# Gated experts on one core: the shared down weights loaded ahead of the second token half, and another order of VectorE's and ScalarE's first steps

**Trace summary.** One profiled execution on the slowest core, in us unless ns is written; L12 is line 12 of the kernel. 1 busy time (PEld: TensorE's weight loads), 2 busy tenths in 40 slices (PEclk: granted clock), 3 DMA queues, 4 the chain that ended last, 5 costly groups with the idle time before them and its releaser, 6 DMA issues.

```text
span 156.5 us, 2311 instructions
## 1 busy us (share of the span) xinstructions
PE 152.4 (97%) x673; PEld 123.7 (79%) x673; DVE 99.6 (64%) x161; ACT 109.1 (70%) x204; POOL 75.8 (48%) x77
## 2 busy tenths in 40 slices
PE   8999899999999999999999999999999999999993
PEld 3867588888888888888888888888888888888873
DVE  0686777766666666666666666656665666666692
ACT  4867867877577757785877667766777677755541
POOL 1538782556455463548255825473547355660000
PEclk9999999999999999999999999999999999999999
DMA  4866006002300150005000600060000000000006
GB/s 158 204 184 201 0 0 205 0 2 93 111 0 0 34 171 0 0 5 196 0 0 0 201 0 0 0 191 10 0 0 2 0 0 0 0 0 4 0 0 134
DMA packets 12726, 8.24 MB, mean 53 GB/s; under 512 B 5040, under 2 KB 10672, under 8 KB 12720
## 3 DMA queue, kind: packets, MB, share of 16 engines
q1 hardware_dynamic: 12144, 7.64, 17.0%
q10 hardware_dynamic: 576, 0.52, 1.0%
HBM read 7.64 MB, written 0.52 MB: 52 GB/s over the span
## 4 chain that ended last, share of the span: by engine, by line
PE 88%; DVE 3%; SPq 2%; DMA 2%; ACT 1%; issue 1%; DVEq 0%
PE y_ps L515 10%; PE y_ps L510 10%; PE y_ps L512 10%; PE u_ps L618 9%; PE u_ps L616 9%; PE g_ps L613 9%; PE g_ps L611 9%; PE g_ps L612 9%; PE u_ps L617 9%; DMA w_raw<-in_L_cond_Sd 2%; SPq L181 2%; DVE h_ps L421 2%; DVE h_lo L426 1%; ACT h_hi L341 1%; SPq L173 1%
## 5 line engine op out<-in xcount | busy, mean ns | idle before, releaser
L421 DVE TENSOR_TENSOR h_ps<-silu,u_ps 128x512 f32<-128x512 f32 x71 | 49.4, 696 | 48.3 <-PE u_ps L618 44.8
L341 ACT ACTIVATE h_hi<-h_ps 128x512 fp32r<-128x512 f32 x71 | 42.6, 600 | 39.7 <-DVE h_ps L421 39.7
L247 POOL TENSOR_TENSOR w_lo<-w_raw,w_hi 128x384 fp32r<-128x384 f32 x32 | 32.4, 1014 | 39.9 <-ACT w_hi L331 39.9
L426 DVE TENSOR_TENSOR h_lo<-h_ps,h_hi 128x512 fp32r<-128x512 f32 x71 | 48.5, 683 | 0.1
L336 ACT ACTIVATE silu<-g_ps 128x512 f32<-128x512 f32 x72 | 42.9, 597 | 0.1
L252 POOL TENSOR_TENSOR xs_lo<-xs,xs_hi 128x512 fp32r<-128x512 f32 x16 | 20.6, 1290 | 16.8 <-ACT xs_hi L327 16.8
L515 PE MATMUL y_ps<-h_lo,w_hi 128*128 128x512 f32 x71 | 27.9, 393 | 0.7 <-DVE h_lo L426 0.7
L510 PE MATMUL y_ps<-h_hi,w_lo 128*128 128x512 f32 x71 | 27.7, 391 | 0.1
L512 PE MATMUL y_ps<-h_hi,w_hi 128*128 128x512 f32 x71 | 27.7, 390 | 0.0
L616 PE MATMUL u_ps<-xs_hi,w_hi 128*128 128x512 f32 x64 | 24.9, 390 | 0.0
L618 PE MATMUL u_ps<-xs_hi,w_lo 128*128 128x512 f32 x64 | 24.9, 390 | 0.0
(11 more groups left out here) (81 smaller groups left out, 116.9 us busy)
## 6 DMA issues: line engine op xcount, KB each, us to landing
w_raw<-in_L_cond_Wg SPq DMA_DIRECT2D x8, 256.0 KB, 2.7
w_raw<-in_L_cond_Wu SPq DMA_DIRECT2D x8, 256.0 KB, 3.0
w_raw<-in_L_cond_Wd SPq DMA_DIRECT2D x8, 256.0 KB, 3.8
w_raw<-in_L_cond_Sg ACTq DMA_DIRECT2D x2, 128.0 KB, 2.9
x_nat<-in_x SPq DMA_DIRECT2D x2, 128.0 KB, 2.7
x_blk<-in_x SPq DMA_DIRECT2D x4, 64.0 KB, 2.8
w_raw<-in_L_cond_Sd SPq DMA_DIRECT2D x1, 256.0 KB, 3.7
out<-y_blk SPq DMA_DIRECT2D x4, 64.0 KB, 2.2
```

Source lines behind the costliest of these rows:

```text
L341: act.activation(h_hi[k % HB][:, :], h_ps[k % BANKS][:, :], ACT.Copy)\
L421: dve.tensor_tensor((to or h_ps[k % BANKS])[:, :], silu[k % BANKS][:, :], u_ps[k % BANKS][:, :], ALU.mult).then_inc(hidden_done, 1)
L426: dve.tensor_tensor(h_lo[k % HB][:, :], h_ps[k % BANKS][:, :], f32(h_hi[k % HB][:, :]), ALU.subtract).then_inc(h_lo_done, 1)
```

**Starting point.**

| what | before |
| --- | --- |
| device time, median of 3 | 157.9 us (157.49 to 157.99) |
| the profiled execution's own time; its span | 157.76 us; 156.5 us |
| TensorE matmul busy | 152.4 us (97%) |
| ScalarE, VectorE, GpSimd busy | 70%, 64%, 48% |
| granted TensorE clock, all 40 slices | 0.9 or more of full speed |
| TensorE's share of the chain that ended last | 88% |
| silu times up (L421), low part of h (L426), each | 696 ns, 683 ns |
| silu (L336), high part of h (L341), each | 597 ns, 600 ns |
| GpSimd's low part of 128x512 (L252), each | 1290 ns |

**Reference program.**

```python
E, B, S, D, F = 8, 8, 128, 128, 512      # all float32
g = einsum('bsd,edf->ebsf', x, Wg); u = einsum('bsd,edf->ebsf', x, Wu)
expert = einsum('be,ebsd->bsd', gates, einsum('ebsf,efd->ebsd', silu(g) * u, Wd))
shared = (silu(x @ Sg) * (x @ Su)) @ Sd
out = x + (1 - sg) * expert + sg * shared
```

**Change tried.**

`Sd` is loaded ahead of the four block loads. VectorE takes the high part of `Sd` before the first product, computes products 0 and 1 back to back, and turns the second half only then; products 2 and 3 also stand together, ahead of the low parts 2 and 3. ScalarE takes the high parts of h 0 and 1 ahead of that of the second half, and silu 2 and 3 back to back. The low part of the second half goes from VectorE to GpSimd, and the matmul that reads it becomes the third of its gate group.

```diff
@@ -115,6 +115,7 @@
         x_hi_done = [sem(f"x_hi_done{i}") for i in range(3)]
         first_gate_hi = sem("first_gate_hi")
         x_lo_done = sem("x_lo_done")
+        second_x_lo = sem("second_x_lo")
         x_t_done = sem("x_t_done")
         x1_turned = sem("x1_turned")
         first_act_hi = sem("first_act_hi")
@@ -175,12 +176,12 @@
             load_tokens(0)
             load_tokens(1)
             load_slices(sp, UP, Su, 0)
+            sp.dma_start(w_raw[0][:, DOWN, :, :], in_rows(Sd)).then_inc(first_down_loaded, DMA)
             for c in range(P // BLK):
 
                 of = x_view[1][:, :, c * BLK:(c + 1) * BLK].rearrange("(s j) q d -> j q s d", j=BLK)
                 sp.dma_start(x_blk[c * BLK:(c + 1) * BLK, :].rearrange("j (q s d) -> j q s d", q=NQ, d=BLK), of)\
                   .then_inc(second_x_loaded, DMA)
-            sp.dma_start(w_raw[0][:, DOWN, :, :], in_rows(Sd)).then_inc(first_down_loaded, DMA)
 
             def load_expert(r, buf):
                 sp.dma_start(w_raw[buf][:, GATE, :, :], in_slices(Wg[r])).then_inc(w_loaded[buf], DMA)
@@ -236,6 +237,9 @@
             pool.wait_ge(first_dve_hi, 2)
             first_lo(DOWN, 0, 1)
             first_lo(DOWN, 1, 4)
+            pool.wait_ge(x_hi_done[2], 1)
+            pool.tensor_tensor(x_lo[:, 1, :], x_t[:, 1, :], f32(x_hi[:, 1, :]), ALU.subtract)\
+                .then_inc(second_x_lo, 1)
 
             def scale(e, h):
                 c = coef[:, e - 1, h * HBATCH:(h + 1) * HBATCH]
@@ -361,10 +365,16 @@
 
             for k in range(BANKS):
                 silu_of(k, k)
-            second_x_hi()
             hidden_hi(0, 0)
             hidden_hi(1, 1)
-            for k in range(BANKS, UNITS):
+            second_x_hi()
+            silu_of(2, 2)
+            silu_of(3, 3)
+            split_next(2, 1, 0, 1, FIRST_PREPARE)
+            hidden_hi(2, 2)
+            hidden_hi(3, 3)
+            split_next(3, 1, 0, 1, FIRST_PREPARE)
+            for k in range(4, UNITS):
                 silu_of(k, k)
                 split_next(k, 1, 0, 1, FIRST_PREPARE)
                 hidden_hi(k, k)
@@ -409,8 +419,8 @@
             first_x_lo(2)
             dve.wait_ge(first_w_loaded[UP][1], DMA)
             first_hi(UP, 2, 4)
-            dve.wait_ge(second_x_loaded, DMA * (P // BLK))
-            dve.transpose(x_t[:, 1, :], x_blk[:, :]).then_inc(x1_turned, 1)
+            dve.wait_ge(first_down_loaded, DMA)
+            first_hi(DOWN, 0, 4)
 
             def hidden(n, k, first=False, to=None):
                 dve.wait_ge(silu_done, n + 1)
@@ -445,19 +455,18 @@
 
             dve.wait_ge(x_t_done, len(PIECES))
             hidden(0, 0, first=True)
-            dve.wait_ge(first_down_loaded, DMA)
-            first_hi(DOWN, 0, 4)
             hidden(1, 1, first=True)
+            dve.wait_ge(second_x_loaded, DMA * (P // BLK))
+            dve.transpose(x_t[:, 1, :], x_blk[:, :]).then_inc(x1_turned, 1)
             hidden_lo(0, 0)
             hidden_lo(1, 1)
-            dve.wait_ge(x_hi_done[2], 1)
-            dve.tensor_tensor(x_lo[:, 1, :], x_t[:, 1, :], f32(x_hi[:, 1, :]), ALU.subtract)\
-               .then_inc(x_lo_done, 1)
             hidden(2, 2)
+            hidden(3, 3)
             factors()
             hidden_lo(2, 2)
-            hidden(3, 3)
-            for k in range(4, UNITS):
+            hidden_lo(3, 3)
+            hidden(4, 4)
+            for k in range(5, UNITS):
                 hidden(k, k)
                 hidden_lo(k - 1, k - 1)
             for k in range(UNITS):
@@ -564,13 +573,14 @@
                 g = g_ps[k % BANKS]
                 if k == NF:
                     pe.wait_ge(x_hi_done[2], 1)
-                    pe.wait_ge(x_lo_done, len(PIECES) + 1)
                 pe.wait_ge(silu_done, k - BANKS + 1)
                 pe.wait_ge(first_act_hi, 1)
                 pe.matmul(g[:, :], w_hi[0][:, GATE, f, :], x_hi[:, h, :], start=True, stop=False)
-                pe.matmul(g[:, :], w_hi[0][:, GATE, f, :], x_lo[:, h, :], start=False, stop=False)
                 pe.wait_ge(first_pool_lo, 1)
-                pe.matmul(g[:, :], w_lo[0][:, GATE, f, :], x_hi[:, h, :], start=False, stop=True)\
+                pe.matmul(g[:, :], w_lo[0][:, GATE, f, :], x_hi[:, h, :], start=False, stop=False)
+                if k == NF:
+                    pe.wait_ge(second_x_lo, 1)
+                pe.matmul(g[:, :], w_hi[0][:, GATE, f, :], x_lo[:, h, :], start=False, stop=True)\
                   .then_inc(gate_done, 1)
 
             def first_up(k):
```

**Effect.** New time over old: 0.9947, so faster.

The kernel after takes 156.87 us (median of 8 runs, 156.60 to 157.38) against 157.88 us before (8 runs, 157.49 to 157.99). The ratio, which is taken over all the runs and is not that of the two medians, is 0.9947, with a 95% interval of 0.9931 to 0.9962. So the gain is 1.0 us by the medians and 0.84 us by the ratio (0.60 to 1.09). The forecast was 156.6 us, a gain of 1.35: the time is near, but the gain is smaller than forecast, and that difference is clear of the noise.

A forecast was written before the change was run, and what follows sets the result against it. TensorE bounds the kernel at a matmul every 0.227 us, with 1.6 us of holes to win. The first routed expert starts near 19.9 instead of 21.27, so 157.9 minus 1.35 is 156.55; predicted 156.6 us, range 156.2 to 157.3.

The forecast's parts named there:

- The bound: TensorE starts a matmul every 0.227 us; only the shared expert has holes, 1.6 us, all that can be won.
- the late down weights as the cause of the large hole: VectorE waits for down weights until 8.65 us; lateness passes through product 1 to product 4, which waits 1.15 us.
- low part 0: On VectorE from 9.4 to 10.1 us; its TensorE matmul, due at 9.93, loses about 0.25 us, a hole that stays.
- Low part 3, now ahead of product 4: In VectorE's list: ready near 14.1 us for a matmul due at 15.6, so the large hole at 16.83 goes.
- The term that was mis-sized: the start: Shared expert stretch taken from 8.79 us; first routed expert near 19.9 instead of 21.27, a gain of 1.35 us.
- The rival for the slower side: Blocks land at 10.7 us, the turn blocks VectorE, TensorE waits until about 12.1; about 158.4 us, chance of slower 0.04.

**Why the direction and most of the size were right, and which steps failed.**

**The bound held.** The forecast read TensorE's pace of a start every 0.227 us, counted 1.60 us of holes (time above that pace) in the shared expert, between the up matmuls of unit 2 and the first routed expert, and took that as all that could be won. In the kernel before, the kernel after and every variant run, the span less the start of the first routed expert was 135.2 us, so the whole effect lay ahead of it and reached the end. The largest hole, 0.87 us, was that of low part 3 at 16.83 us, behind product 4. (Product k and low part k are VectorE's two items for unit k.)

**The main cause of the gain is the pairing of units 2 and 3 on both engines.** Silu 2 and 3 stand back to back on ScalarE, products 2 and 3 on VectorE, and their low parts follow ahead of product 4. The kernel before with this alone took 156.97 us, ratio 0.9944 (0.9927 to 0.9960), against 156.87 us and 0.9947 (0.9931 to 0.9962) for the whole change. Before, the two small steps for the factors and low part 2 stood between products 2 and 3 on VectorE, so that product 3 started at 13.65 us, 2.1 us after product 2. Its high part and silu 4, which stand behind it on ScalarE, and product 4, which waits for silu 4, were late with it. With the pairing product 3 starts at 11.74 us and product 4 at 14.38 instead of 15.49, low part 3 is done ahead of product 4, and the hole of 0.87 us is gone. From there on the alternation of the two engines gives a product every 1.85 us in both kernels (before at 15.49, 17.34 and 19.19 us), faster than TensorE's nine matmuls of a unit (9 x 0.227 = 2.04 us), so it was never too slow, only late, and a shift made once lasts. Both engines had to be paired, by an estimate from the rows, as no run paired one alone: silu 3 stood on ScalarE behind the high part of h 2 and ended at 13.35 us, so product 3, freed on VectorE alone, would have come 0.3 us earlier and not 1.9. The same bound holds for moving only the factors away.

**The step that failed: the late down weights as the cause of the large hole.** The forecast said that their load, which opened the chain of waits, handed its lateness on through product 1 to product 4 and low part 3. In the trace before, that chain of waits is there. But with the order alone changed and the load left late, product 2 was as late as before (11.49 us against 11.55), and product 4 still came at 14.92 instead of 15.49: the large hole was gone, and the kernel took 157.48 us, ratio 0.9982 (0.9967 to 0.9998), with a new hole of 0.52 us at low part 0, because in the new order the first products stand behind the down weights. And in the trace in which product 1 came 0.29 us earlier and only low part 3 was moved, product 3 came 0.09 us earlier, since the factors and low part 2 stood ahead of it. With only the load moved forward the kernel took 158.0 us, ratio 1.0010 (0.9996 to 1.0023), and the hole was still 0.78 us; that run alone would not decide it, as product 1 was late there too (9.27 us), now behind the blocks and TensorE. The load mends only what the order breaks. The sum came out as well as it did since it followed the lists item by item, with everything changed at once.

The forecast also misread when that load was issued: at 4.94 us, where its 3.68 us begin, and not at about 4.3. With the change it was issued at 2.13 us and there by 6.18, against 6.5 forecast; nothing hung on it.

**"Low part 3, now ahead of product 4" was half of the reason.** The forecast closed the large hole with that place in the list. With that move alone the hole went one unit on, from 16.83 to 18.70 us, 0.77 us long, and the time was 157.65 us, ratio 0.9992 (0.9979 to 1.0004). The product has to come earlier too.

**The term that was mis-sized: the start, and with it the gain.** The start is that of the up matmuls of unit 2 on TensorE. The forecast gain was 1.35 us; the medians differ by 1.01, and the ratio gives 0.84. In the single traces the first routed expert started at 20.50 us and not near 19.9, 0.77 us earlier than before. Of the holes 1.21 us went (1.60 to 0.39), 0.14 less than the 1.35 forecast; low part 0 lost 0.22 us, as forecast (0.25), but low part 2, behind the factors, lost 0.1 that was not in the sum. The rest of what is missing in the trace, 0.44 us, is the start. The forecast took the 8.79 us of the one trace before for the start of the stretch in both kernels, and in the trace after it was 9.23. Two more warm-up matmuls in both showed what that means. The kernel before started 0.95 us later but reached its first routed expert only 0.26 us later, since its holes took up the rest; the kernel after started 0.56 us later and got there 0.55 us later. So the gain depends on the start. From a start at 8.79 us the kernel after would reach the routed experts 1.2 us ahead (an estimate, 1.60 - 0.39, if its holes stayed the same), and from starts near 9.75 us it was 0.48 us ahead. The median of 1.0 us lies between. How the starts are spread over the untraced runs is not known, so that the start explains the whole shortfall is likely and not shown.

**The rival for the slower side did not come up.** It wanted the blocks of the second token half 4 us later, at 10.7 us; with the load ahead of them and the turn in its old place, VectorE began the turn at 7.44 us instead of 6.70, and the kernel after asks for them only at 9.15.

**The low part of the second half on GpSimd** took 1.31 us from 10.60 to 11.91, ahead of its reader at 12.66, as forecast (1.29). But with it back on VectorE the holes were 0.36 us against 0.39, and the kernel took 157.27 us, ratio 0.9961 (0.9943 to 0.9979), an interval that overlaps that of the whole change. The move gains nothing by the holes, as the small steps for the factors take up most of the difference: in both kernels they ended with an instruction of GpSimd, and low part 2 began 0.27 to 0.28 us after its end.

**What stays open.** The start varied from 8.79 to 9.61 us among single traces of the seven kernels with the old number of warm-up matmuls. The four with the load behind the blocks started at 8.79 to 9.18 us, the three with it ahead at 9.23 to 9.61. That may be chance with so few traces, or a small cost of the early load; no run tells the two apart. With the delay put into both, the starts were 9.74 and 9.79 us. The time left for the early load, the late turn and the move to GpSimd together, beyond the pairing, is also open: the intervals of the two ratios overlap almost wholly. So is how the gain is shared between the pairing on ScalarE and that on VectorE, beyond the estimate above. And with the load behind the blocks the down weights let VectorE go on at 8.65 us in the trace before and at 8.07 with the order alone changed, and were there without a wait by 8.24 and 8.37 in two others; no run says why.

**What to carry to other kernels.**

When two engines hand a tile back and forth, compare their period with the bound engine's before looking for a late input. If the period is the shorter (here 1.85 us against 2.04), the waits come from something that stood in the way once. Look for it in the lists (here 1.5 us of other work between two products). Here one pair of items done back to back on both engines took it out of the way, while moving the single item that was waited for only moved the hole to the next round. Holes of the bound engine also soak up a late start (0.69 of 0.95 us here), so the gain of closing them can be smaller on the median than in the one trace it is counted from. A late input at the head of the chain of waits is a suspect: price it by the items that would in fact move.

**What the runs showed of the hardware that was not expected.**

**A small VectorE instruction ended with a GpSimd instruction.** The first of the two small steps for the factors, over 128x8 elements, lasted 0.28 to 0.66 us in eight of the nine traces, and in all eight it ended 0.03 to 0.04 us after the end of GpSimd's low part of the next expert's weights, whenever it had begun (before at 12.81 and 12.78 us, after at 13.03 and 12.99). In the ninth, the kernel before with low part 3 moved, it began 0.08 us ahead of GpSimd's instruction and lasted 0.16 us, and then the second step lasted 0.96 us instead of 0.28 and ended 0.13 us after GpSimd's. The program has no wait between these steps and that instruction. What holds them is not shown, as no run moved GpSimd's instruction by itself; products and low parts of 128x512 ran beside it at nearly their usual length.

**TensorE's early matmuls change their pace at another moment in each trace, and the start follows it.** Lines of TensorE's timeline, first of the kernel before, then of the kernel after, then of the kernel before with only the load moved:

```profile
3.46 0.38 PE L522 MATMUL y_ps<-ident,x_nat 128*128 128x128 f32 x2
```

```profile
3.61 0.66 PE L531 MATMUL y_ps<-ident,x_nat 128*128 128x128 f32 x2
...
5.30 0.42 PE L553 MATMUL g_ps<-x_hi,w_lo 128*128 128x256 f32 x2
5.55 0.40 PE L549 MATMUL g_ps<-x_hi,w_hi 128*128 128x256 f32 x2
```

```profile
5.25 0.63 PE L544 MATMUL g_ps<-x_hi,w_lo 128*128 128x256 f32 x2
5.68 0.63 PE L540 MATMUL g_ps<-x_hi,w_hi 128*128 128x256 f32 x2
```

Two transposes take 0.38 us before and 0.66 us after. At the same time of the trace, two matmuls of 256 columns take 0.25 us from start to start in the kernel after (5.30 to 5.55) and 0.43 us with only the load moved (5.25 to 5.68, and again to 6.11). In that trace, and in the one of the kernel after with the low part back on VectorE, the slow pace lasted until about 6 us, and those had the latest starts of the seven (9.61 and 9.58 us). The warm-up matmuls ahead of all this had run without a gap since 0.78 us in every kernel. The two paces fit the two levels of the clock: the two added warm-up matmuls of the last experiments lengthen their group from 2.93 to 3.78 us in the kernel after, 0.43 us for 512 columns, which is 1.2 GHz, and 0.227 us for 512 columns is near 2.4 GHz. The granted clock reads 1.00 over all these stretches of the kernels before and after, so that column does not show the step; the starts do.

The Trainium skill, "TensorE: Matmul & The Clock Gate", Part 1 (The HAM clock gate), says that the number of matmuls at the slow clock differs from run to run of one and the same kernel. Single traces of seven kernels that do the same early work on TensorE agree with that; no kernel was traced twice here.
